# First attention: projections three tiles ahead inside the head loop, heads in two 64-row tiles in float32

### What is the reference?

```python
x = layer_norm(x, ln_x_w, ln_x_b)                 # here: the context
latents = layer_norm(latents, ln_l_w, ln_l_b)     # here: the rows
q = latents @ Wq
kv_input = jnp.concatenate([x, latents], axis=1)
k, v = jnp.split(kv_input @ Wkv, 2, axis=-1)
q, k, v = map(to_heads, (q, k, v))                # 8 heads of 64
q = l2norm(q) * q_scale
k = l2norm(k) * k_scale
sim = jnp.einsum('bhid,bhjd->bhij', q, k) * SCALE
sim = jnp.where(full_mask, sim, max_neg)          # masks context rows
attn = jax.nn.softmax(sim.astype(jnp.float32), axis=-1)
out = jnp.einsum('bhij,bhjd->bhid', attn, v)
out = out.transpose(0, 2, 1, 3).reshape(b, m, INNER)
return layer_norm(out @ Wo, ln_o_w, ln_o_b)
```

### What was edited?

- Only three tiles are projected before the head loop; tile t + 3 is projected in the turn of tile t, alternately in two PSUM banks, and ScalarE both squares and copies the results (the copies were VectorE's).
- Queries and keys stay whole in float32. Each pair of heads is computed as two matmuls of 64 rows, one on the upper and one on the lower half of the array; the scores for the maxima use bfloat16 copies.
- The shifted scores use one place of two banks for both halves of the keys in turn; the maxima have one of two banks; all transposes of queries, keys and layer-norm rows share one bank; mixed heads and outputs share one bank. The output of tile t - 1 is finished and normalised in the turn of tile t.
- The quantisation of the second feed-forward's weights, the transposes of the context and the values of the second attention move into the turns of the loop. The loops are unrolled.

```diff
-        raw = big1[:, :].rearrange("p (b k n) -> p b k n", b=B, k=3)
+        raw = big1[:, 0:2 * 3 * H * DH0].rearrange("p (s k n) -> p s k n", s=2, k=3)
...
-        halves = sb("halves", [P, B, 2 * H * DH0], F32R)
-        kT_hi = [halves[:, i, :].rearrange("p (a n) -> p a n", a=PAIRS) for i in range(2)]
-        kT_lo = [halves[:, 2 + i, :].rearrange("p (a n) -> p a n", a=PAIRS) for i in range(2)]
-        qz_hi = [halves[:, 4 + i, :].rearrange("p (a e n) -> p a e n", a=PAIRS, e=2) for i in range(2)]
-        qz_lo = [halves[:, 6 + i, :].rearrange("p (a e n) -> p a e n", a=PAIRS, e=2) for i in range(2)]
+        kT0 = [sb(f"kT0{i}", [P, PAIRS, 2 * P]) for i in range(2)]
+        qT0 = [sb(f"qT0{i}", [P, PAIRS, P]) for i in range(2)]
+        k_bf0 = sb("k_bf0", [P, PAIRS, 2 * P], BF16)
+        q_bf0 = sb("q_bf0", [P, PAIRS, P], BF16)
...
+        turn = lambda k: R[k % 2]
+        XP, OUT = O
...
+            def square_and_save(t, k):
+                bank = turn((0, 2, 3)[k])
                 act.wait_ge(projected, count(t, (0, 2, 3)[k], 5))
                 act.wait_ge(summed, count(t - 1, k, 3))
...
+                nc.scalar.activation(sq[:, k, :], bank[:, :], ACT.Square).then_inc(squared, 1)
+                if t >= 2:
+                    act.wait_ge(A.input_ready, count(t - 2))
+                nc.scalar.activation(raw[:, t % 2, k, :], bank[:, :], ACT.Copy).then_inc(copied, 1)
...
+            def queries(t):
+                act.wait_ge(A.xposed, count(t, 1, 3))
                 act.wait_ge(A.shifted, count(t - 2, 1, 2))
...
+                nc.scalar.activation(qT0[t % 2][:, :, :], XP[:, :].rearrange("p (a n) -> p a n", a=PAIRS), ACT.Copy)\
+                    .then_inc(A.qT_ready, 1)
+            def for_maxima(t):
+                act.wait_ge(A.qT_ready, count(t))
+                act.wait_ge(A.scored, count(t - 1, 1, 2))
+                nc.scalar.activation(q_bf0[:, :, :], qT0[t % 2][:, :, :], ACT.Copy)
+                act.wait_ge(A.kT_ready, count(t, 1, 2))
+                nc.scalar.activation(k_bf0[:, :, :], kT0[t % 2][:, :, :], ACT.Copy).then_inc(A.bf_ready, 1)
+            def exponentials(t, c):
+                act.wait_ge(A.shifted, count(t, c, 2))
+                act.wait_ge(A.mixed, count(t - 1, 1, 2))
+                nc.scalar.activation(pe_room[:, c * H * P:(c + 1) * H * P], S[0][:, :], ACT.Exp,
+                                     bias=0.0 if c else maskcol[:, t:t + 1]).then_inc(A.expd, 1)
...
+            for t in range(B):
+                exponentials(t, 0)
+                if t >= 1:
+                    outT(A, t - 1, OUT, 512)
+                if t + 1 < B:
+                    queries(t + 1)
+                exponentials(t, 1)
+                if t >= 1:
                     save_y(t - 1)
...
+                if t + 1 < B:
+                    for_maxima(t + 1)
+                if t + 3 < B:
+                    square_and_save(t + 3, 0)
+                    save_v(t + 3, 0)
+                    square_and_save(t + 3, 1)
+                if t + 4 < B:
+                    operands(t + 4)
+                if t + 1 < B:
+                    max_rows0(t + 1)
+                if t + 3 < B:
+                    square_and_save(t + 3, 2)
+                    save_v(t + 3, 1)
+                if t == 5:
+                    act.wait_ge(ctxT_ps, 1)
+                    for g in range(2):
+                        last = nc.scalar.activation(ctxT[:, g * 512:(g + 1) * 512], R[g][:, :], ACT.Copy)
+                    last.then_inc(ctxT_rdy, 1)
...
+            def keys(t, half):
+                dve.wait_ge(A.xposed, count(t, 2 * half, 3))
+                dve.wait_ge(A.shifted, count(t - 2, 1, 2))
+                nc.vector.tensor_scalar(kT0[t % 2][:, :, half * P:(half + 1) * P],
+                                        XP[:, :].rearrange("p (a n) -> p a n", a=PAIRS), kscol[:, :], None, ALU.mult)\
+                    .then_inc(A.kT_ready, 1)
+            def maximum(t, g):
+                dve.wait_ge(A.scored, count(t, g, 2))
+                dve.wait_ge(A.maxT, count(t - 2))
+                nc.vector.tensor_reduce(negmax0[t % 2][:, :, 2 * g:2 * g + 2],
+                                        S[1][:, :].rearrange("p (e a n) -> p e a n", e=2, a=2), axis=AX.X, op=ALU.max,
+                                        negate=True).then_inc(A.maxed, 1)
...
+            keys(0, 0)
+            keys(0, 1)
+            maximum(0, 0)
+            maximum(0, 1)
             dve.wait_ge(ld["bc"], 64)
...
+            for t in range(B):
+                if t + 1 < B:
+                    keys(t + 1, 0)
+                if t >= 1:
+                    weight_levels(t)
+                if t + 1 < B:
+                    keys(t + 1, 1)
+                divide(t, 0)
+                if t >= 1:
+                    y_sums(t - 1)
+                    y_mean(t - 1)
+                    center_y(t - 1)
+                if t + 1 < B:
+                    maximum(t + 1, 0)
+                if t + 4 < B:
+                    normalize(t + 4)
+                if t + 3 < B:
+                    sum_squares(t + 3, 0)
+                divide(t, 1)
+                if t >= 1:
+                    residual(t - 1)
+                if t + 1 < B:
+                    maximum(t + 1, 1)
+                if t >= 1:
+                    x_sums(t - 1)
+                    x_mean(t - 1)
+                if t >= 6:
+                    v1_biased(2 * t - 12)
+                    v1_biased(2 * t - 11)
+                if t + 3 < B:
+                    sum_squares(t + 3, 1)
+                    sum_squares(t + 3, 2)
+                if t >= 1:
+                    x_rows_normed(t - 1)
...
+            def project(t, k):
+                if k in (0, 2):
+                    pe.wait_ge(lnT_ready, count(t, k // 2, 2))
+                pe.wait_ge(*((v_saved, count(t - 1, 1, 2)), (copied, count(t - 1, 2, 3)), (copied, count(t, 0, 3)),
+                             (v_saved, count(t, 0, 2)), (copied, count(t, 1, 3)))[k])
+                operand = cT[t % 2] if k < 2 else lT[t % 2]
+                weights = (wkv_s[:, 0:512], wkv_s[:, 512:1024], wq_s[:, :], wkv_s[:, 0:512], wkv_s[:, 512:1024])[k]
+                mm(turn(k)[:, :], operand, weights, start=True, stop=True).then_inc(projected, 1)
...
+            for t in range(3):
+                project(t, 0)
+                project(t, 1)
+                transposes(t + 1)
+                for k in range(2, 5):
+                    project(t, k)
...
+            tiles64 = [(e, slice(64 * e, 64 * e + 64)) for e in range(2)]
+            def scores_for_max(t, g):
+                if g == 0:
+                    pe.wait_ge(A.bf_ready, count(t))
                     pe.wait_ge(A.mblk_ready, count(t - 1))
                 else:
...
+                    pe.wait_ge(A.maxed, count(t, 0, 2))
+                for e, rows in tiles64:
+                    mm(S[1][:, e * 512:(e + 1) * 512], pairsel[rows, 0, :],
+                       maskrow[rows, t, :].unsqueeze(1).broadcast_to([64, 2, 2 * P]), start=True, stop=False)
+                for pair in (2 * g, 2 * g + 1):
+                    for e, rows in tiles64:
+                        at = e * 512 + (pair % 2) * 256
+                        last = mm(S[1][:, at:at + 256], q_bf0[rows, pair, :], k_bf0[rows, pair, :], start=False,
+                                  stop=pair % 2 == 1)
+                last.then_inc(A.scored, 1)
+            def max_transpose(t):
+                pe.wait_ge(A.maxed, count(t, 1, 2))
+                mm(S[1][:, 0:P], negmax0[t % 2][:, :, :].rearrange("p e r -> p (e r)"), ident_bf[:, :], start=True,
+                   stop=True).then_inc(A.maxT, 1)
+            def shifted_scores0(t, c):
+                if c == 0:
+                    pe.wait_ge(A.mblk_ready, count(t))
+                    pe.wait_ge(A.expd, count(t - 1, 1, 2))
+                else:
+                    pe.wait_ge(A.expd, count(t, 0, 2))
                 for pair in range(PAIRS):
...
+                    for e, rows in tiles64:
+                        at = e * 512 + pair * P
+                        mm(S[0][:, at:at + P], pairsel[rows, pair, :], mblk[t % 2][rows, :], start=pair == 0, stop=False)
+                for pair in range(PAIRS):
+                    for e, rows in tiles64:
+                        at = e * 512 + pair * P
+                        last = mm(S[0][:, at:at + P], kT0[t % 2][rows, pair, c * P:(c + 1) * P],
+                                  qT0[t % 2][rows, pair, :], start=False, stop=pair == PAIRS - 1)
+                last.then_inc(A.shifted, 1)
...
+                for h in range(4 * g, 4 * g + 4):
+                    for c in range(2):
+                        at = c * H * P + (h % 2) * 512 + (h // 2) * P
+                        last = mm(OUT[:, (h % 4) * VN:(h % 4 + 1) * VN], pe_room[:, at:at + P],
+                                  v0[:, t, c, h * V0:h * V0 + VN], start=(c == 0), stop=(c == 1))
```

(229 more changed lines are left out.)

542 lines of the change are left out of this document (181 added, 361 removed).

### What did one profiled run look like?

How to read it: one execution, slowest core, us unless ns; L and a number is a source line. 1 busy time by engine, 2 the same in 40 slices (tenths; PEclk the granted TensorE clock), 3 DMA queues, 4 the chain that set the end, 5 groups by cost and what they waited for, 6 DMA issues and landing times.

```text
span 342.9 us, 5699 instructions
## 1 busy us (share of the span) xinstructions
PE 280.0 (82%) x1826; PEld 196.6 (57%) x1834; DVE 249.9 (73%) x615; ACT 140.6 (41%) x255; POOL 111.6 (33%) x101
## 2 busy tenths in 40 slices
PE   0379979969999999999996899978499997746955
PEld 0234434648888988888886555452355554325644
DVE  5756999644557677677787877789648788499793
ACT  1127758415144244344132244257545554311221
POOL 8123999982130430400113411240002232251110
PEclk9999999957999999999999999999679999895785
DMA  4920000000000000020000000000000000000001
GB/s 155 261 96 0 1 0 0 0 2 0 2 0 3 0 0 0 6 57 0 1 3 0 0 2 0 1 3 0 0 2 2 3 2 0 2 0 1 16 15 32
DMA packets 9533, 5.71 MB, mean 17 GB/s; under 512 B 2180, under 2 KB 8999, under 8 KB 9511
## 3 DMA queue, kind: packets, MB, share of 16 engines
q1 hardware_dynamic: 8720, 4.30, 4.7%
q10 hardware_dynamic: 791, 1.14, 1.0%
HBM read 4.92 MB, written 0.52 MB: 16 GB/s over the span
## 4 chain that ended last, share of the span: by engine, by line
PE 58%; DVE 21%; ACT 8%; issue 7%; DMA 2%; SPq 1%; POOL 1%; ACTq 0%; DVEq 0%
PE outs L1425 8%; PE outs L1679 3%; PE ring L1391 3%; PE scores L1646 3%; ACT pe_room L698 2%; PE ring L1375 2%; PE ring L1394 2%; PE scores L1338 2%; PE scores L1346 2%; PE scores L1727 2%; PE scores L1349 2%; PE outs L1351 2%; PE scores L1340 2%; DMA x_rows<-in_x 2%; PE ring L1438 2%
## 5 line engine op out<-in xcount | busy, mean ns | idle before, releaser
L394 POOL TENSOR_TENSOR rn<-ssq,mhalf 128x24 f32 (+1 forms) x8 | 33.2, 4165 | 12.6 <-DVE ssq L845 12.6
L886 DVE TENSOR_REDUCE negmax<-ring 128x2 bf16<-128x512 f32 x32 | 22.1, 690 | 16.5 <-PE ring L1394 15.2
L1425 PE MATMUL outs<-big,pe_room 128*128 (+1 forms) x256 | 33.2, 275 | 0.0
L1425 PEld LDWEIGHTS outs<-big,pe_room 128*128 128x128 f32 x256 | 31.0, 191 | 0.5
L398 POOL TENSOR_TENSOR qkn<-big,rn 128x1536 f32<-128x1536 f32 x8 | 22.1, 2762 | 18.0 <-PE ring L1375 18.0
L574 ACT ACTIVATE halves<-ring 64x512 fp32r<-64x512 f32 x16 | 9.5, 591 | 41.6 <-PE ring L1375 41.5
L1411 PE MATMUL scores<-halves 128*128 128x256 f32 x64 | 24.9, 388 | 0.2 <-DVE mblk L893 0.2
L844 DVE COPY big<-scores 128x512 f32 (+1 forms) x24 | 16.5, 685 | 8.8 <-ACT pe_room L530 8.7
L698 ACT ACTIVATE pe_room<-scores 128x1024 f32<-128x1024 f32 x16 | 16.3, 1027 | 14.7 <-PE scores L1646 14.7
L468 POOL TENSOR_SCALAR vpe<-mv 128x1 f32<-128x1 f32 x8 | 2.1, 265 | 55.8 <-DVE mv L1152 55.8
L1394 PE MATMUL ring<-halves 128*128 128x256 f32 x64 | 20.3, 403 | 0.0
(11 more groups left out here) (262 smaller groups left out, 755.5 us busy)
## 6 DMA issues: line engine op xcount, KB each, us to landing
cst<-in_consts ACTq DMA_DIRECT2D x1, 518.0 KB, 3.3
c_rows<-in_ctx SPq DMA_DIRECT2D x1, 512.0 KB, 7.1
qkn<-in_w SPq DMA_DIRECT2D x1, 512.0 KB, 7.5
x_rows<-in_x SPq DMA_DIRECT2D x1, 512.0 KB, 6.6
wkv_s<-in_wkv SPq DMA_DIRECT2D x1, 512.0 KB, 4.1
out_rows<-x_rows SPq DMA_DIRECT2D x8, 64.0 KB, 1.6
bc<-in_vecs ACTq DMA_DIRECT2D x1, 384.0 KB, 6.2
qkn<-in_qweights SPq DMA_DIRECT2D x1, 384.0 KB, 6.6
```

What stands on the lines that cost most here:

```text
L394: nc.gpsimd.tensor_tensor(rn[:, t, :], ssq[:, t, :], mhalf[:, :], ALU.pow).then_inc(normed, 1)
L886: nc.vector.tensor_reduce(negmax[par][:, 2 * pair:2 * pair + 2], R[PAIR_BANK[pair]][:, :].rearrange("p (h n) -> p h n", h=2), axis=AX.X, o ...
L1425: last = mm(O[pair // 2][:, (h % 4) * VN:(h % 4 + 1) * VN], probs[half][:, h, :], v[:, t, half, h * width:h * width + VN], start=(half == ...
```

### How long did it take before?

| what | value |
|---|---|
| time, median of 3 runs | 344.69 us (344.67 to 346.4) |
| profiled execution, its own time | 344.7 us |
| its span | 342.9 us |
| mean granted TensorE clock | 0.924 |
| TensorE matmuls busy | 280.0 us (82%) |
| VectorE busy | 249.9 us (73%) |
| ScalarE busy | 140.6 us (41%) |
| GpSimd busy | 111.6 us (33%) |

### What did the forecast say?

The prediction took TensorE to bound the rebuilt stretch. An earlier loop start (-25 us), a longer loop (+14) and a sooner end behind it (-3) summed to -14 us: 330 us, range 320 to 341.

### What happened to the run time?

New time over old: 1.0252, so slower.

The changed kernel takes 354.49 us (353.57 to 355.11, 4 runs), the kernel before beside it 344.91 us (344.67 to 346.4): a ratio of 1.0252, 95% interval 1.0212 to 1.0292. It is slower by about 9 us. The profiled execution's span, from its first to its last instruction, grew from 342.9 to 352.9 us.

The account below looks back on a forecast made before the run.

Parts of the forecast that it names:

- What bounds the tile: Head loop, tiles with projections: TensorE's sum of about 14.3 us plus waits, taken as 15.7 us for each of five.
- the wait term of the tile: Head loop: 1.4 us allowed above TensorE's 14.3 us for single PSUM places and VectorE's work between the maxima.
- The tiles without projections: Last three tiles of the head loop: TensorE's sum about 10 us, taken as 12.5 us each.
- The start: Before the head loop: 25 projections leave, 21.5 us, and the chain loses about 3.5 us; loop starts some 25 us earlier.
- the start-up chain: First tile's transposes, splits and maxima between projections and first shifted scores: about 3.5 us less without the splits.
- The scores in two 64-row tiles: Head loop: scores in two 64-row tiles side by side cost 2.1 us a tile instead of about 3.8.
- The end of the stage: Behind the loop: transposes of the normalised rows come about 3 us sooner relative to the last mix, without quantisation between.
- The other side: Head loop: single-buffer waits stretch every tile over 18 us, adding 28 us and more, near 350 us; slower chance 0.07.

### Why was the prediction wrong?

The main cause is that, in the changed order, VectorE's normalisation and residual are held by GpSimd's scaling of queries and keys, and that this happens between the two maxima on which the next tile's scores wait. With GpSimd's scaling moved a few steps forward in its own order, and nothing else changed, the kernel went from 1.0252 to 0.9896 of the time before, about 12 us. With the normalisation and the residual moved out from between the maxima instead, in VectorE's order alone, it went to 0.9875. With both it went to 0.9803 (339.67 us), hardly shorter in the loop than with VectorE's order alone, so the two edits removed the same thing.

In the trace with the scaling moved, the normalisation fell from 2.5 to 0.34 us in three tiles and the residual from 1.4 and 1.7 to 0.34 us in two. The three groups of VectorE's rows that were held account for 9.3 us: 7.8 + 1.8 + 5.2 us of busy time in the changed kernel against 1.4 + 1.4 + 2.7. The stretch up to the feed-forward block shortened by 11.9 us. Most of the other 2.6 us goes with the granted clock: in the changed kernel, behind a wait of 2.9 us for the second maximum, the first half of the seventh tile's shifted scores took 2.02 us where a half otherwise took 1.11, and that tile took 17.2 us at a granted clock of 0.83; with the scaling moved it took 15.0 us at 1.00.

The hold is half of the miss. The forecast was 14 us faster and the trace is 10 us longer: 24 us, of which 16.7 lie in the head loop, 6.7 in the start and 0.8 behind the loop. Point by point:

- **What bounds the tile.** The failed step is the wait term of the tile. The prediction summed TensorE's work, 14.3 us in a tile with projections, and allowed 1.4 us of waits for VectorE's list of maxima, divisions, sums and statistics. Each item of that list was taken at its length in the kernel before, with no look at what GpSimd does at that moment. The waits were 2.7 us. The work was underrated too, 15.5 us busy instead of 14.3, which together made 18.2 us. Where VectorE's and GpSimd's work no longer met, the tile took the forecast 15.7 us, but that agreement is luck: it was 15.4 us of work and 0.3 us of waits. There TensorE's sum did set the tile, for with the projections of the loop cut to 64 of 512 columns as well it fell to 13.8 us. The trace of before had the warning, in the same normalisation by tile name (min, median, max in ns):

```profile
L837 DVE TENSOR_SCALAR ln_room<-c_rows,mv,rstd x8: 335/339/2643, 19.4 to 54.4; 128x128 f32 x6, 128x128 f32<-128x128 f32 x2
```

The long one began at 43.32, beside two of GpSimd's scalings (GpSimd's timeline):

```profile
40.40 5.48 POOL L398 TENSOR_TENSOR qkn<-big,rn 128x1536 f32<-128x1536 f32 x2
45.84 24.84 POOL L394 TENSOR_TENSOR rn<-ssq,mhalf 128x24 f32 x6
```

The last normalisation of the attention's rows showed it too, beside which GpSimd scaled weights from 188.66 on for 2.10 us (VectorE's timeline):

```profile
185.26 0.35 DVE L991 TENSOR_SCALAR y_rows<-x_rows,mv,rstd 128x128 f32<-128x128 f32 x1 [0.67 <-POOL rstd L424]
...
188.73 2.11 DVE L991 TENSOR_SCALAR y_rows<-x_rows,mv,rstd 128x128 f32<-128x128 f32 x1 [0.66 <-POOL rstd L424]
```

- **The tiles without projections.** Forecast 37.5 us for three, measured 43.2. They have a residual held for 1.35 us, and the low clock in one tile. With both orders changed the three still take 40.5 us: in the first two TensorE works for 11.8 and 12.7 us where about 10 was forecast, and waits 2.3 us in each.
- **The start.** Forecast 25 us earlier, 21.5 for the projections and 3.5 for the start-up chain; measured 18.3. The projections ended only 19.9 us earlier: fifteen took 21 us, 1.4 us each instead of 0.86, since two banks in turn wait for ScalarE, which now squares and copies. With five banks instead of two they ended 5.2 us sooner. From their end to the first shifted scores it took 17.0 us against 15.4 before, so the chain grew by 1.6 us instead of losing 3.5. The preparation of weights in it took 4.9 us (5.0 before); the first tile's own transposes, copies and maxima took about 12 us against about 10.5. The mean granted clock was low in this stretch in both kernels, 0.65 and 0.69. The five banks did not make the loop start earlier, but that is no clean test of the start: it made the preparation wait 2.6 us for ScalarE, and the preparation then took 8.7 us. What would set the start free was not found.
- **The scores in two 64-row tiles.** This was right in kind: 16 passes of 128 columns take 0.95 us, that is 59 ns each. An estimate for one pass alone is 107 ns, from the 0.43 us that a pass of 512 columns took in the projections. Scores with selectors cost 2.5 us a tile against about 3.8 before (forecast 2.1).
- **The end of the stage.** Forecast 3 us sooner behind the last mix, measured 2.2.
- **The other side.** The prediction's way to a slower kernel was that waits on single buffers stretch every tile to over 18 us, ending near 350 us, with a chance of 0.07. That is nearly the measured time, but by luck: three tiles of eight were over 18 us, and for another reason. Its sum does not come out either, since 28 us more in the loop than in the forecast gives 358 us. The single places in PSUM stayed in all these runs; the kernel became 1 to 2% faster than before without undoing them. What they still cost was not measured.

The Trainium skill describes the mechanism: by its page "SBUF — State Buffer", section "Who interferes with whom", VectorE and GpSimd share one pair of ports, and whoever comes first holds it for a whole instruction; the VectorE forms that can be blocked are those in a two-port mode and, against a GpSimd operation that reads SBUF, those with two SBUF inputs. The traces agree for the normalisation (2.49 us) and the two-input residual (up to 1.69 us), and also in what is spared: a maximum read from PSUM and a sum over one SBUF input keep their 1.22 and 0.67 us beside the same scaling. In one point they do not fit the page's rule that the first comer holds the pair for the whole instruction. With VectorE's order alone changed, the same normalisation started at 95.00, beside GpSimd's inverse norms of 92.43 to 96.64, and took 0.34 us. In the kernel before, two more took 0.34 us, at 49.81 and 54.44, amid the six inverse norms in a row that took 24.84 us, 4.1 us each. Why the inverse norms do not hold the normalisation stays open.

### What carries over to other kernels?

Before work is put between two operations of a chain, look at what GpSimd does at that moment as well as at VectorE, which does the work: one 0.34 us operation became 2.5 us, and moving either partner mended it. A sum of one engine's work is a floor of a tile; write the next chain beside it, here 13.8 against 15.7 us, since work taken from the floor is worth only the difference. And where another engine holds the tile, work taken from TensorE can come back as a slower clock: of 19 us of matmuls taken away, 10 came back in this way and 7 as waits.

### What did the runs show of the hardware?

Taking 88% of the columns of 25 projections away from the changed kernel won about 1 us of 354 by the medians, and the intervals of the two ratios overlap. The granted clock of the whole run fell from 0.902 to 0.872, and the first half of one tile's shifted scores ran at the lower of the two levels, 1.2 GHz (2.02 us for 16 passes against 1.11), after waits of 2.0 and 1.5 us for the normalisation and the second maximum. GpSimd's operation of 24 inverse norms (4.2 us) did not hold VectorE operations on SBUF: the normalisation of 128 columns kept its 0.34 us and a two-input operation on 1,120 columns took 1.31 us beside it, as did a two-input operation of the same size while GpSimd was idle. Its scaling of 1,536 columns (2.76 us) held the same normalisation for 2.49 us.
